# A vision-transformer tower on one core: the second half of the output projection goes to the other half of the array and another PSUM bank, and the final residual sum goes ahead of the gate

### Which function is being tuned?

```python
h = tok(x, L0_tok_W, L0_tok_b)                  # 64 x 196 x 192
h = h + attn(layernorm(h), ...)                 # causal, 12 heads
# ffn, on x = layernorm(h):
gate = softmax(relu(x @ Wg1 + bg1) @ Wg2 + bg2) # top 2 of 3 experts -> w_e
ys = [causal attention of expert e]             # expert 0: q convolved over 3 tokens
combined = (ys * w_e[..., None]).reshape(Bx, Tx, Cx)
h = h + (combined @ Wp + bp)
```

### What does the change do?

The side part and the whole part of block 0 stay on `LOW` and in bank W1. Block 1 takes `HIGH` for its side part and is written to bank Y0, whose list of users gets one more entry. The residual sum becomes two operations, one for each bank. On VectorE it moves ahead of the gate's four small operations; on GpSimd the bias of the projection is added one step later than before, early in the step and not at its end.

```diff
     "Y": [("c1", C, "cexp", 2), ("c2", C, "cexp", 4), ("f1", F, "fexp", 2), ("c3", C, "cexp", 6),
-          ("c4", C, "cexp", 8)],
+          ("c4", C, "cexp", 8), ("f4", F, "res_ready", 1)],
...
                 def bias_last(st):
-                    k = st.slot(DE, QUAD)
-                    wait_ready(pool, st, "xn2_ready", DE)
+                    k = st.slot(F, QUAD)
+                    wait_ready(pool, st, "xn2_ready", F)
...
                     if full[NEXT]:
                         deviation_first(st)
+                    if full[F]:
+                        bias_last(st)
                     if full[C]:
                         causal_c(st, 1)
...
                     if full[C]:
                         causal_c(st, 3)
-                    if full[DE]:
-                        bias_last(st)
...
+                F4_SIDES = (LOW, HIGH)
+
+                def f4_to(b):
+                    return (W[0:TB, 1, 0:D], Y[0:TB, 0, 0:D])[b]
+
                 def f4_whole(st):
                     st.wait_bank(pe, sem, "W1", "f4")
+                    st.wait_bank(pe, sem, "Y", "f4")
                     wait_ready(pe, st, "combT_ready", F)
-                    blocks_whole(1, LOW, combT, wp, D)
+                    for b in range(2):
+                        whole_part(f4_to(b), F4_SIDES[b], block_rows(combT, b), wp, True)
 
                 def f4_side(b):
-                    block_side(1, LOW, combT, wp, D, b, "fin_ps")
+                    side_part(f4_to(b), F4_SIDES[b], block_rows(combT, b), wp).then_inc(sem["fin_ps"], 1)
...
-                    nc.vector.tensor_tensor(flat(res[:, k]), W[0:TB, 1, 0:2 * D], flat(h2[:, st.slot(F, QUAD)]), ALU.add
-                                            ).then_inc(sem["res_ready"], 1)
+                    for b, x in enumerate((W[0:TB, 1, 0:D], Y[0:TB, 0, 0:D])):
+                        ins = nc.vector.tensor_tensor(res[:, k, b, :], x, h2[:, st.slot(F, QUAD), b, :], ALU.add)
+                    ins.then_inc(sem["res_ready"], 1)
...
                     if full[DE]:
                         convolve(st)
                         gate_in(st)
-                        gate_first(st)
                     if full[F]:
                         residual_last(st)
+                    if full[DE]:
+                        gate_first(st)
```

### Where does the old version spend its time?

One profiled execution on the slowest core, in us unless ns is written; L12 is line 12 of the kernel. 1 busy time (PEld: TensorE's weight loads), 2 busy tenths in 40 slices (PEclk: granted clock), 3 DMA queues, 4 the chain that ended last, 5 costly groups with the idle time before them and its releaser, 6 DMA issues.

```text
span 1813.3 us, 46697 instructions
## 1 busy us (share of the span) xinstructions
PE 1705.5 (94%) x16884; PEld 1462.9 (81%) x16884; DVE 1258.7 (69%) x4071; ACT 836.5 (46%) x1985; POOL 866.4 (48%) x2190
## 2 busy tenths in 40 slices
PE   6999758999999999999999999999999999999986
PEld 6999646888888888888888888888888888888875
DVE  6411235777777778877777777777787777777753
ACT  0000024555555555555555555555555555555541
POOL 2000024555555555555555555555555555555531
PEclk9999868999999999999999999999999999999986
DMA  8777412222222222222222222222122222222100
GB/s 294 249 254 256 156 51 55 62 62 62 62 55 59 59 59 58 58 57 62 62 62 62 62 62 60 55 62 59 54 56 59 62 62 63 62 62 62 53 11 11
DMA packets 149102, 144.93 MB, mean 80 GB/s; under 512 B 19856, under 2 KB 143760, under 8 KB 144528
## 3 DMA queue, kind: packets, MB, share of 16 engines
q1 hardware_dynamic: 134736, 132.40, 24.8%
q10 hardware_dynamic: 14144, 9.64, 1.6%
HBM read 64.00 MB, written 19.27 MB: 46 GB/s over the span
## 4 chain that ended last, share of the span: by engine, by line
PE 71%; DVE 7%; issue 4%; SPq 2%; ACT 2%; DMA 2%; POOL 1%; DVEq 0%; POOLq 0%; ACTq 0%
PE Z L778 19%; PE W L778 17%; PE X L778 13%; PE Y L778 9%; PE W L851 5%; PE W L774 3%; PE W L927 3%; SPq L605 2%; PE Z L774 1%; DVE mxb L1289 1%; DMA ha<-h_tokens 1%; DVE qksum L1303 1%; DVE stat L1264 1%; PE W L1031 1%; ACT probs L1124 1%
## 5 line engine op out<-in xcount | busy, mean ns | idle before, releaser
L1289 DVE TENSOR_REDUCE mxb<-X 98x5 f32<-98x490 f32 (+1 forms) x512 | 291.2, 610 | 83.7 <-PE X L778 83.2
L1124 ACT ACTIVATE probs<-Y 98x490 f32<-98x490 f32 (+1 forms) x512 | 243.4, 526 | 197.6 <-PE Y L778 197.4
L669 POOL TENSOR_SCALAR_AFFINE_SELECT probs<-probs 98x294 f32<-98x294 f32 x512 | 260.3, 532 | 0.0
L666 POOL TENSOR_TENSOR hold<-mhalf 98x1 f32<-98x1 f32 x320 | 62.6, 196 | 277.4 <-ACT probs L1124 232.8
L1323 DVE TENSOR_SCALAR conv_t<-fq,convs 64x196 f32<-64x196 f32 x64 | 56.9, 889 | 196.5 <-ACT fq L1110 196.5
L778 PE MATMUL Z<-xnT,tables 128*96 128x196 f32 (+1 forms) x1024 | 163.5, 347 | 0.8 <-ACT xnT L1107 0.7
L646 POOL TENSOR_TENSOR rstd<-vare,mhalf 98x2 f32<-98x2 f32 x64 | 45.3, 708 | 238.4 <-DVE vare L1272 237.1
L778 PE MATMUL Y<-qstack,kstack 99*98 99x196 bf16 (+1 forms) x1536 | 145.9, 231 | 12.6 <-DMA qstack<-mT 6.7
L778 PE MATMUL X<-maskn,ident 98*98 98x294 bf16 (+2 forms) x704 | 139.6, 287 | 13.3 <-DVE mxb L1289 6.7
L322 PE MATMUL Y<-weff,xts 128*128 128x192 f32 x768 | 132.2, 329 | 15.4 <-DVE weff L397 15.4
L778 PE MATMUL X<-kstack,qstack 96*98 96x196 bf16 (+1 forms) x1536 | 142.6, 229 | 0.0
(11 more groups left out here) (158 smaller groups left out, 4056.3 us busy)
## 6 DMA issues: line engine op xcount, KB each, us to landing
qstack<-parts SPq DMA_DIRECT2D x384, 73.5 KB, 2.7
kstack<-parts SPq DMA_DIRECT2D x384, 73.5 KB, 2.7
xts<-xt SPq DMA_DIRECT2D x24, 1152.0 KB, 5.5
ha<-h_tokens SPq DMA_DIRECT2D x64, 147.0 KB
hr<-h_tokens SPq DMA_DIRECT2D x64, 147.0 KB
out<-res SPq DMA_DIRECT2D x64, 147.0 KB
h_tokens<-hos ACTq DMA_DIRECT2D x96, 96.0 KB, 3.7
xts<-xe SPq DMA_DIRECT2D x8, 1152.0 KB, 5.5
```

The source lines that it names most:

```text
L666: nc.gpsimd.tensor_tensor(hold[:, n:n + 1], mhalf[:, 0:1], mhalf[:, 1:2], ALU.subtract)
L669: nc.gpsimd.affine_select(out=own_blocks, in_=own_blocks, compare_op=ALU.is_ge, fill=0.0, base=0, pattern=[[0, E], [1, TB]], channel_multi ...
L1124: nc.scalar.activation(probs[:, g, bank, 0:USED[bank]], Y[0:TB, bank, 0:USED[bank]], ACT.Exp).then_inc(sem["cexp"], 1)
L1289: nc.vector.tensor_reduce(mxb[:, g, 5 * bank:5 * bank + blocks], X[0:TB, bank, 0:blocks * TB].rearrange("p (n j) -> p n j", n=blocks), AX_ ...
```

### How long did it take before?

| | before |
|---|---|
| time, median of 3 runs | 1812.65 us (1804.63 to 1819.7) |
| profiled execution, time and span | 1815.0 us, 1813.3 us |
| PE (TensorE matmul) busy | 1705.5 us, 94% |
| PEld (TensorE weight load) busy | 1462.9 us, 81% |
| DVE (VectorE) busy | 1258.7 us, 69% |
| ACT (ScalarE) busy | 836.5 us, 46% |
| POOL (GpSimd) busy | 866.4 us, 48% |
| DVE idle ahead of the convolution's first operation (L1323, 64 times) | 196.5 us, released by ACT's write of fq |
| share of PE in the chain that ended last | 71% |
| mean granted clock of TensorE | 0.972 of full speed |

### What happened to the run time?

The edit saved 1.2% of the run time.

The changed kernel took 1789.37 us (median; 1786.98 to 1792.12), the kernel before 1814.04 us beside it. The ratio is 0.9877, with a 95% interval of 0.9853 to 0.99: 1.2% faster. The ratios are those recorded with the runs and can differ by up to 0.22 percentage points from the quotient of the medians; executions of one kernel spread over 0.7% (the kernel before beside the experiments: 1806.32 us at a mean granted clock of 0.979, 1818.23 us at 0.971).

A forecast was written before the change was run, and what follows sets the result against it. The prediction held that not TensorE alone but a loop through VectorE, ScalarE and GpSimd sets the 23.5 us step. Of a possible 47 us (64 x 0.74 us) almost none would come off: 1809 us, between 1790 and 1822 us.

The forecast's parts named there:

- the expected mechanism: In the repeated step, TensorE's gains turn into longer waits on other engines; almost none of 47 us comes off.
- The move of the bias on GpSimd takes nothing from a busy stretch.: On GpSimd in each step: moving the projection's bias sum was counted as removing no busy time.
- The loop through VectorE, ScalarE and GpSimd keeps its length, and so does the step.: Across these three engines in the repeated step: the loop's length and the 23.5 us step were to stay unchanged.
- The projection's overlap: On TensorE's output projection: about two of eight matmul slots, 1.68 us in all, could overlap, saving 0.42 us a step.
- the scores' wait for the convolution: At the scores' weight load, after 0.17 us idle: the projection's gain was to become a longer wait there.
- The transposes of y: On TensorE: their 0.32 us late start should go, but that gain ends at the 9-row transposes, behind VectorE's maxima.
- the order of sum and gate: On VectorE ahead of the maxima: the maxima follow both in either order; splitting the sum costs about what reordering returns.
- The feared slower case: On VectorE: gate operations and split sum push the maxima back 0.3 us in each of 64 steps, giving about 1831 us.
- The 1765 us: Whole kernel, if all removed work lay on the path setting the end: 64 x 0.74 us = 47 us off.

### Why was the prediction wrong in its main step, and where it was right?

The main cause of the 1.2% is that two things held the scores of the experts (TensorE's products of their queries and keys) nearly alike, and the change shortened both, so that each of 64 steps took 23.09 us and not 23.50 us. One was VectorE's convolution of the first expert's queries, which a GpSimd sum, the bias of the projection, stretched from 1.49 to 2.45 us by running at the same time; moving the bias early in the next step freed it. The other was TensorE's own work ahead of the scores, which the projection on both halves of the array made 0.32 us shorter. Alone, the move of the bias gave a ratio of 0.9971, and the projection 1.0035; together they gave 0.9901, and with the sum ahead of the gate 0.9877. In the kernel before, the weight load of the scores waited 0.17 us, until 0.12 us after the convolution's end, and their matmuls lost nothing by it: any work taken from TensorE ahead of them would only have lengthened that wait. In the changed kernel the load waits for nothing and starts 0.75 us after that end. Of the 0.41 us that a step lost, 0.32 us is the projection, and most of the rest is VectorE's maxima of the scores, which begin 0.03 us after the scores' end and not 0.14 us. That 1789 us lies at the edge of the predicted range owes nothing to the expected mechanism, which left no such gain.

Point by point:

- "The move of the bias on GpSimd takes nothing from a busy stretch." This is the step that failed. It counted the bias as nothing without asking what ran beside it on VectorE. The bias (1009.80 to 1010.83) lay over the convolution, whose second operation took 1.06 us with it and 0.48 us without. That the bias itself is done early does not matter: with the change whole and one useless GpSimd sum at the bias's old place the kernel took 1804.05 us, as with the bias put back, 1803.88 us. A fill, which only writes, was tried in the sum's place too. The Trainium skill describes such contention on its page SBUF — State Buffer, section Who interferes with whom: VectorE and GpSimd share a pair of SBUF ports, and a VectorE instruction with two SBUF inputs contends with a GpSimd instruction that reads SBUF, not with one that only writes. By that rule the convolution's two-input operation should be held by a sum and not by a fill, and the trace agrees: 1.07 us beside the sum, 0.41 us beside the fill.
- "The loop through VectorE, ScalarE and GpSimd keeps its length, and so does the step." It followed from the step that failed. The convolution, which is part of VectorE's way to the scores, got 0.96 us shorter, and the step 0.41 us.
- The projection's overlap, put at 0.42 us a step, measured 0.32 us (1.68 to 1.36 us). The 64-row products run in pairs, but the passage to them from the 128-row products stayed, with 0.25 us of idle weight load in both kernels. That the scores' wait for the convolution would take it all is what happens as long as the convolution is late: with the projection alone changed, that wait grew from 0.17 to 0.49 us and the time did not fall. It was wrong for the whole change, since the wait itself went.
- The transposes of y, behind the scores, started 0.32 us late, because the residual sum held their bank. With the sum earlier this was expected to come up again at the later 9-row transposes, which follow VectorE's maxima. That was right for all but 0.08 us: from the scores' end to those transposes it was 2.95 us and is 2.87 us. The new place of the sum was not needed to free them: with the bias alone moved the transposes of y do not wait either, since VectorE is through with the convolution and the sum earlier.
- That the order of sum and gate does not matter to the maxima holds once the convolution is early: the gate put ahead again gave 0.9901 against 0.9877, with overlapping intervals. With a late convolution it does not hold: there the sum ahead of the gate was worth 15 us by the ratios (0.9953 against 1.0035) and 10 us by the steps, since the maxima start 0.04 us after the scores' end with it and 0.19 us with the gate ahead, behind VectorE's last operation. The feared slower case, the gate behind the sum pushing the maxima back by 0.3 us, did not come; what was slower, by 0.35%, was the split sum with the gate ahead of it and the bias late.
- The 1765 us, if all that the change takes away lay on the path, counted 0.74 us a step; 0.41 us came.

What stays open: why the convolution's first operation waits for one of the two GpSimd selects that run beside it in some kernels and for both in others (below), and what the sum ahead of the gate is worth alone, which no run tried.

### What carries over to other kernels?

Read what runs on GpSimd at the same time as a VectorE operation that is slower than its best: the minimum against the median in the trace (here 413 and 1054 ns) shows it, and a GpSimd instruction with nothing waiting for it can still set the length of a step. When two things that end at nearly the same time hold the same work, taking either away alone shows little (here 0.9971 and 1.0035); try them together before giving one up. And the order of instructions on an engine counted here only while that engine came last at the next join: about 10 us a run with the late convolution, nothing that the step shows with the early one.

### What did the runs show of the hardware?

- The convolution's second operation, with two SBUF inputs, took 1.06 us beside GpSimd's sum and 0.41 us beside its fill.
- The convolution's first operation, `tensor_scalar` with one SBUF input, is held by GpSimd instructions too, even by a fill that reads nothing: 1.90 us when it ended behind the fill, 0.37 us at its fastest in the kernel before. The page SBUF — State Buffer of the Trainium skill, section Who interferes with whom, counts `tensor_scalar` among the operations that can enter a two-port mode, where their operands allow it, and then contend with GpSimd; the trace fits that, though it does not name the mode.
- It does not always get its turn after the GpSimd instruction under way. It starts 0.04 to 0.05 us after the first of two selects in all the steps shown. With nothing queued behind the selects it took 0.51 us and ended 0.11 us after the first one's end (the first alone takes 0.44 us, from 1021.00), with the second under way. With a sum queued it took 0.93 us and ended 0.13 us after the second (1006.53 against 1006.40). With a fill queued it took 0.93 us in some steps, and in others 1.90 us and ended 0.11 us after the fill. Why is not settled by these runs.
